# A routed feed-forward by sorted tokens instead of masks, and a new arrangement of one attention's sums and maxima

## The chip, the cores and the metric

The kernel runs on one core of a Trainium2 chip. A core has five engines that run their own instruction streams and meet at semaphores: PE (TensorE, matrix products), DVE (VectorE), ACT (ScalarE), POOL (GpSimd) and SP (SyncE, which only issues transfers). They share an on-chip memory (SBUF) and eight banks of accumulators (PSUM), each 128 partitions by 512 numbers of 32 bits. The metric is the device time of one launch, in microseconds. A difference of less than 0.2% is what a measurement of this kernel can't tell from none.

## The reference

Eight stages follow each other on the same 2048 tokens (4 batches of 512) with 128 features. Each normalizes x, computes something and adds it to x. Two of them are touched. The second stage is a "fast feed-forward" in three copies, q, k and v, followed by an attention without heads:

```python
def _fff(x, node_w, node_b, w1, b1, w2, b2):
    for _ in range(DEPTH):                      # 4 levels, 15 nodes, 16 leaves
        score = einsum('nd,nd->n', xf, node_w[cur]) + node_b[cur]
        cur = 2 * cur + 1 + (score >= 0)
    sel = one_hot(leaf, N_LEAVES)
    hidden_all = relu(einsum('nd,ldh->lnh', xf, w1) + b1[:, None, :])   # 64 wide
    hidden = hidden_all * sel.T[:, :, None]
    return einsum('lnh,lho->no', hidden, w2) + sel @ b2
attn = softmax(einsum('bqd,bkd->bqk', q, k) * scale)
return einsum('bqk,bkd->bqd', attn, v)
```

So each token takes one of 16 small networks (128 to 64 to 128), three times over. The third stage, the "second mixer", is attention with 16 heads of 8 features within each batch, with a projection at the end. Its softmax subtracts each row's maximum.

## The kernel before

x and the normalized h are kept transposed, features on partitions, one bank wide (512 tokens) per batch. fp32 products are two passes on PE each.

**The feed-forward** is dense. For a batch, PE computes all 15 node scores of the three trees at once (`nodes`), DVE turns them into bits (`gates`), and for each of 24 pieces (3 trees by 8 pieces of two leaves) `hidden_chunk` computes the hidden values of two leaves for all 512 tokens and adds `offpath`, a product of the bits with a table that is hugely negative wherever the leaf isn't the token's. ACT and DVE take turns at bias and relu, which makes the others zero, and `out_of` sums over all leaves. The softmax of the batch follows (`attend`, and DVE's chain of maximum, exponent, reciprocal and scaling), then the values. Three batches run in a hardware loop, the fourth is written out, with the normalization and the first q and k of the next stage put beside its products. All weights of the trees are loaded ahead.

**The second mixer** goes batch by batch, in four groups of four heads. PE does two things in turn: `score_for_max`, the scores of a group two ahead, in bf16 parts, into banks 0 and 1, which DVE reduces to maxima (`maximum`, one bank an instruction); and `score`, the transposed scores with the maxima subtracted by three more rows of the stack, into banks 2 and 3, of which ACT takes the exponent. `values` sums over keys, with the denominator in a ninth row. At the end of a group the denominators are turned to tokens (`sum_by_token`, four products), inverted and spread on DVE (`invert_sums`), turned back (`spread_inverse`, four products), multiplied in (`divide_heads`) and projected (`project`). SP moves the parts through DRAM (`bounce`, `stack`, `stack_maxima`).

The order on every engine is the order in which the code is written. What matters for the prediction: an engine does nothing past a wait that isn't met, SP and the queues that it feeds included.

## Time and profile before

| | |
|---|---|
| median of 3 runs | 1277.53 us (1276.95 to 1277.98) |
| the profiled execution | 1279.55 us, span 1277.7 us |
| the feed-forward, from the norm's end to the last values | 43.3 to 313.3 us |
| second mixer, first maxima, then the loop of groups | 313.3 to 337, 337 to 602 us |
| the rest (five more stages) | 602 to 1277.7 us |

Times in the profile count from the start of the span, in microseconds. A row of the timeline has the start, the length, the engine, the line, the operation with output and inputs, a count if several were joined, and in brackets how long the engine had been idle and what ended that. SPq is the issue of a transfer on SP's queue, not the transfer. One clock column gives the TensorE clock granted, as a share of 2.4 GHz; 0.5 is 1.2 GHz.

### The profile page before, as it was taken

The numbers are of one execution on the slowest core, as the hardware profiler recorded it, in microseconds if no ns is written. First come the engines' busy times: TensorE is split into PE (matmuls) and PEld (weight loads), VectorE is DVE, ScalarE is ACT, GpSimd is POOL, SyncE is SP. The second block draws the span as 40 slices with busy tenths as digits, with TensorE's granted clock in tenths as the row PEclk, the third lists the DMA queues.
The fourth block names the chain that finished last, engine by engine and source line by source line (L and its number), as shares of the span: only waits on it lengthen the run. The fifth ranks groups of instructions, "written<-read, shape, count | busy, mean of one in ns | idle before, by whom it ended". The sixth has DMA issues, their size and how long they took to land.

```text
span 1277.7 us, 13121 instructions
## 1 busy us (share of the span) xinstructions
PE 1078.4 (84%) x3938; PEld 490.0 (38%) x3976; DVE 653.5 (51%) x1283; ACT 500.9 (39%) x928; POOL 182.7 (14%) x160
## 2 busy tenths in 40 slices
PE   4898989897889898998956958677777999997677
PEld 2353535354233343333414633222224444442333
DVE  2213131333878787771512335599974555543444
ACT  4322222323256464665402425665652222226510
POOL 9000000000000000000073540266630000000000
PEclk8999999998699999998787989799996999999779
DMA  7600000030021211104013430000000000000001
GB/s 186 211 2 0 0 0 0 1 80 1 20 63 39 63 39 48 34 20 133 3 35 81 122 90 7 1 0 1 0 1 0 1 1 0 0 0 0 1 0 33
DMA packets 60306, 42.05 MB, mean 33 GB/s; under 512 B 17480, under 2 KB 57277, under 8 KB 60164
## 3 DMA queue, kind: packets, MB, share of 16 engines
q1 hardware_dynamic: 57956, 38.74, 11.0%
q0 software_dynamic: 2304, 2.76, 0.7%
q8 instruction: 22, 0.36, 0.1%
q14 instruction: 24, 0.20, 0.1%
HBM read 29.53 MB, written 13.67 MB: 34 GB/s over the span
## 4 chain that ended last, share of the span: by engine, by line
PE 62%; DVE 13%; issue 13%; ACT 8%; SPq 2%; DMA 1%; POOL 1%; DVEq 0%; ACTq 0%; POOLq 0%
PE psum L558 60%; ACT sb_scr L1242 5%; DVE sb_scr L1709 3%; DVE sb_scr L1979 2%; DVE sb_scr L1988 2%; ACT psum L1242 1%; DVE sb_small L1672 1%; PE psum L1014 1%; SPq L339 1%; PE psum L996 0%; DVE sb_x L1592 0%; DVE sb_h L1575 0%; ACT L1242 0%; DVE sb_scr L1613 0%; DVE sb_scr L1612 0%
## 5 line engine op out<-in xcount | busy, mean ns | idle before, releaser
L1242 ACT ACTIVATE sb_scr<-psum 128x512 f32<-128x512 f32 (+3 forms) x632 | 314.2, 536 | 531.6 <-PE psum L558 407.8
L558 PE MATMUL psum<-sb_h,sb_wide 128*128 (+1 forms) x448 | 222.4, 602 | 1.1 <-DVE sb_scr L1642 1.1
L1709 DVE TENSOR_REDUCE sb_scr<-psum 128x1 f32<-128x512 f32 x256 | 163.6, 685 | 41.6 <-PE psum L558 41.3
L558 PE MATMUL psum<-sb_scr,sb_wide 128*128 128x512 f32 x256 | 132.4, 598 | 6.2 <-DVE sb_scr L2050 5.9
L558 PEld LDWEIGHTS psum<-sb_h,sb_wide 128*128 128x128 f32 x448 | 84.9, 194 | 97.6 <-issue 97.2
L558 PE MATMUL psum<-sb_kstack,sb_qstack 96*128 96x512 bf16 x256 | 104.3, 411 | 18.5 <-DVE sb_scr L1709 16.5
L526 POOL DMA_INDIRECT expert_in<-sb_scr x32 | 31.3, 979 | 599.0 <-DVE sb_scr L1874 589.5
L1655 DVE TENSOR_SCALAR sb_scr<-psum,sb_b 128x512 f32<-128x512 f32 x48 | 36.0, 751 | 149.5 <-PE psum L558 139.5
L1242 ACT ACTIVATE sb_scr<-psum,sb_b 128x512 f32<-128x512 f32 x60 | 40.8, 687 | 154.1 <-PE psum L558 149.5
L558 PE MATMUL psum<-sb_wparts,sb_pick 96*128 96x512 bf16 (+1 forms) x192 | 67.1, 406 | 38.8 <-DVE sb_scr L1988 29.1
L545 POOL TENSOR_TENSOR sb_scr<-sb_scr 128x512 f32<-128x512 f32 x64 | 81.0, 1269 | 104.3 <-ACT sb_scr L1242 104.3
L558 PE MATMUL psum<-sb_qstack,sb_kstack 128*128 128x512 bf16 x231 | 89.3, 394 | 1.3 <-ACT sb_scr L1242 0.8
L2044 DVE TENSOR_TENSOR sb_scr<-psum,sb_scr 128x512 f32<-128x512 f32 x64 | 44.2, 691 | 77.1 <-ACT sb_scr L1242 76.6
L1979 DVE TENSOR_TENSOR_SCAN sb_scr<-psum,sb_scr 128x512 f32<-128x512 f32 x64 | 77.9, 1219 | 9.9 <-ACT psum L1242 9.9
L558 PE MATMUL psum<-sb_scr,sb_v 128*32 128x512 f32 x512 | 71.4, 631 | 0.5 <-ACT sb_scr L1242 0.4
L558 PEld LDWEIGHTS psum<-sb_scr,sb_wide 128*128 128x128 f32 x256 | 48.5, 192 | 57.8 <-issue 28.1
L558 PE MATMUL psum<-sb_scr,sb_eye 128*128 128x512 f32 x128 | 66.8, 604 | 0.5 <-DVE sb_scr L1988 0.5
L558 PEld LDWEIGHTS psum<-sb_qstack,sb_kstack 128*128 128x128 bf16 x256 | 25.5, 102 | 82.5 <-ACT sb_scr L1242 55.7
L558 PEld LDWEIGHTS psum<-sb_wparts,sb_pick 96*128 96x128 bf16 x192 | 14.7, 100 | 108.9 <-DVE sb_scr L1988 77.9
L2050 DVE TENSOR_TENSOR sb_scr<-psum,sb_scr 128x512 f32<-128x512 f32 x64 | 44.3, 692 | 8.3
L1575 DVE TENSOR_TENSOR sb_h<-psum,sb_scr 128x512 f32<-128x512 f32 x28 | 19.4, 692 | 56.9 <-ACT sb_scr L1242 56.8
L558 PEld LDWEIGHTS psum<-sb_kstack,sb_qstack 96*128 96x128 bf16 x256 | 25.5, 99 | 54.0 <-DVE sb_scr L1709 34.0
(225 smaller groups left out, 1355.8 us busy)
## 6 DMA issues: line engine op xcount, KB each, us to landing
sb_qstack<-q_bounce SPq DMA_DIRECT2D x48, 96.0 KB
sb_kstack<-k_bounce SPq DMA_DIRECT2D x144, 32.0 KB
expert_in<-sb_scr SPq DMA_DIRECT2D x4, 645.0 KB, 6.6
sb_scr<-expert_in SPq DMA_DIRECT2D x8, 322.5 KB
expert_out<-sb_scr SPq DMA_DIRECT2D x4, 512.0 KB, 6.2
sb_wide<-L_ffn_W SPq DMA_DIRECT2D x2, 1024.0 KB, 7.4
sb_scr<-expert_out SPq DMA_DIRECT2D x8, 256.0 KB, 4.5
q_bounce<-sb_scr SPq DMA_DIRECT2D x12, 128.0 KB, 2.4
```

The source lines that it names most:

```text
L339: sp.dma_start(dst, src).then_inc(sem(group), 16)
L526: nc.gpsimd.indirect_dma_start(out=expert_in, out_offset=bass.IndirectOffsetOnAxis(ap=scatter_at[:, k, t:t + 1], axis=0), in_=h_rows[k][:, ...
L545: nc.gpsimd.tensor_tensor(drive[:, n % RB, :], dtx[:, b, :], bcast_b[:, n % RB, :], ALU.mult).then_inc(sem("drive_ready"), 1)
L558: return nc.tensor.matmul(out_, w, r, start=start, stop=stop, **kw)
L1242: return nc.scalar.activation(out_, in_, func, **kw)
L1575: v.tensor_tensor(h[:, b, :], bank(b % ring), rstd[:, b, :], ALU.mult).then_inc(ln_done, 1)
L1655: v.tensor_scalar(hidden[:, c, :], bank(i % 3), b1[:, t, c:c + 1], 0.0, ALU.add, ALU.max).then_inc(sem("hid_dve"), 1)
L1709: v.reduce_max(headmax[:, g % 2, t, j:j + 1], bank(i % ring), AX.X).then_inc(sem("maxed"), 1)
L1979: v.tensor_tensor_scan(state[:, i % RB, :], bank(4 + i % RD), drive[:, i % RB, :], 0.0, ALU.mult, ALU.add).then_inc(sem("scanned"), 1)
L1988: v.tensor_tensor(read[:, i % 2, :], bank(2 + i % RC), state[:, i % RB, :], ALU.mult).then_inc(sem("read_ready"), 1)
L2044: v.tensor_tensor(prod0[:, r, :], bank(s0 + 1), gact0[:, r, :], ALU.mult).then_inc(sem("prod2_ready"), 1)
L2050: v.tensor_tensor(hid0[:, r, :], bank(4 + e % 2), prod0[:, r, :], ALU.mult).then_inc(sem("hid2_ready"), 1)
```

## The change

**The feed-forward, sorted.** Nodes are scored with tokens on partitions for all batches at once. DVE follows the four levels (`reach0`) to a one-hot leaf for each of 16 tiles of 128 tokens and three trees, PE counts tokens per leaf and the tokens before each one, and DVE makes from it a slot for each token (`slot_at`) in a table of 32 tiles of 128 rows per tree, in which each tile holds tokens of one leaf only, and the leaf of each tile (`leaf_at`). POOL scatters h, turned to rows, to three tables in DRAM (48 indirect transfers, one per tile and tree). Then 24 chunks of four tiles are worked: SP reads the leaf of each tile from memory into a register and loads that leaf's packed weights (128 rows of 193 numbers), and it loads the chunk's rows; PE turns them, computes the hidden values and the outputs; ACT does bias and relu and issues the store; DVE copies. POOL gathers the rows back by `slot_at` (48 more indirect transfers), PE turns q and k, and the softmax runs as before. There is no `offpath` any more, and the tables are cleared at the start by 12 stores that SP issues. The work of the next stage that lay beside the fourth batch's products now lies beside the softmax of batches 1 to 3. Hardware loops in both stages are written out.

SP's part:

```diff
+            def load_leaves(c):
+                for g in range(c * CHUNK, (c + 1) * CHUNK):
+                    if g >= W_RING:
+
+                        sp.wait_ge(sem("tiles0_done"), g // CHUNK - W_RING // CHUNK + 1)
+                    which = sp.value_load(leaf_at[0:1, g:g + 1], min_val=0, max_val=NTREE * LEAVES - 1)
+                    sp.dma_start(w_ring[:, g % W_RING, :], a["tree_rows"][which]).then_inc(w0_loaded[c % len(w0_loaded)], 16)
+
+            def load_chunk(c):
+                f, n = divmod(c, NCHUNK // NTREE)
+                if n == 0:
+                    sp.wait_ge(qk_moved[f], ROWS0)
+                if c >= 4:
+
+                    sp.wait_ge(sem("rows_turned"), c - 3)
+                sp.dma_start(x_rows0[:, c % 4], leaf_rows_in[f][n]).then_inc(stacked[c % 4], 16)
+
+            sp.wait_ge(sem("leaves_known"), 1)
+            for c in range(2):
+                load_leaves(c)
+            for c in range(NCHUNK):
+                load_chunk(c)
+                if c + 2 < NCHUNK:
+                    load_leaves(c + 2)
+
```

POOL's:

```diff
 
 
+            pool.wait_ge(sem("leaves_cleared"), 16 * 4 * NTREE)
+            pool.wait_ge(sem("h_rows_ready"), NB)
+            pool.wait_ge(sem("slots_known"), 1)
+            for f in range(NTREE):
+                for t in range(NT):
+                    nc.gpsimd.indirect_dma_start(
+                        out=leaf_in[f], out_offset=bass.IndirectOffsetOnAxis(ap=slot_at[:, t, f:f + 1], axis=0),
+                        in_=h_rows0[:, t, :], in_offset=None, bounds_check=SLOTS0 - 1, oob_is_err=False).then_inc(qk_moved[f], 16)
+
+            def gather0(f, t, group):
+                nc.gpsimd.indirect_dma_start(
+                    out=tokens0[f][:, t, :], out_offset=None, in_=leaf_out[f],
+                    in_offset=bass.IndirectOffsetOnAxis(ap=slot_at[:, t, f:f + 1], axis=0)).then_inc(group[t // TT], 16)
+
+            def wait_for_tree(f):
+                for r in range(4):
+                    pool.wait_ge(gathered_sem[r], 16 * (NCHUNK // NTREE // 4) * (f + 1))
+
+            wait_for_tree(0)
+            for f in range(NTREE):
+                pool.wait_ge(qk_moved[f], ROWS0)
+            for t in range(NT):
+                gather0(0, t, qk_moved)
+            wait_for_tree(1)
+            for b in range(NB):
+                for t in range(b * TT, (b + 1) * TT):
+                    gather0(1, t, qk_moved)
+                if b == 0:
+                    wait_for_tree(2)
+                for t in range(b * TT, (b + 1) * TT):
+                    gather0(2, t, v_moved)
+
             pool.wait_ge(sem("result_cleared"), 64)
```

PE's part of the chunks, and ACT's:

```diff
+            def turn_rows(c):
+                pe.wait_ge(stacked[c % 4], 16 * (c // 4 + 1))
+                if c >= 2:
+
+                    pe.wait_ge(sem("xT_ready"), c - 1)
+                for j in range(CHUNK):
+                    m = nc.tensor.transpose(psum[:, c % 2, j * P:(j + 1) * P], x_rows0[:, c % 4, j, :], eye[:])
+                m.then_inc(sem("rows_turned"), 1)
+
+            def hidden_tiles(c):
+                pe.wait_ge(sem("xT_ready"), c + 1)
+                if c >= 2:
+
+                    pe.wait_ge(sem("hid_ready"), c - 1)
+                pe.wait_ge(w0_loaded[c % len(w0_loaded)], 16 * CHUNK * (c // len(w0_loaded) + 1))
+                for j in range(CHUNK):
+                    g = c * CHUNK + j
+                    m = mm(psum[0:LEAF_W, 2 + c % 2, j * P:(j + 1) * P], w_ring[:, g % W_RING, 0:LEAF_W],
+                           xT0[:, c % 2, j * P:(j + 1) * P], skip_group_check=True)
+                m.then_inc(sem("hid0_done"), 1)
+
+            def out_tiles(c):
+                pe.wait_ge(sem("hid_ready"), c + 1)
+                if c >= 2:
+
+                    pe.wait_ge(sem("y_ready"), c - 1)
+                for j in range(CHUNK):
+                    g = c * CHUNK + j
+                    m = mm(psum[:, 4 + c % 2, j * D:(j + 1) * D], hidT0[0:LEAF_W + 1, c % 2, j * P:(j + 1) * P],
+                           w_ring[0:LEAF_W + 1, g % W_RING, LEAF_W:LEAF_W + D], skip_group_check=True)
+                m.then_inc(sem("tiles0_done"), 1)
+
+            for c in range(NCHUNK + 2):
+                if c >= 2:
+                    out_tiles(c - 2)
+                if c < NCHUNK:
+                    turn_rows(c)
+                if 1 <= c <= NCHUNK:
+                    hidden_tiles(c - 1)
+
```

```diff
+            def store_chunk(c):
+                act.wait_ge(sem("y_ready"), c + 1)
+                f, n = divmod(c, NCHUNK // NTREE)
+                nc.scalar.dma_start(leaf_rows_out[f][n], y_rows0[:, c % 4].rearrange("p (j d) -> p j d", j=CHUNK)).then_inc(gathered_sem[c % 4], 16)
+
+            for c in range(NCHUNK):
+                act.wait_ge(sem("hid0_done"), c + 1)
+                if c >= 2:
+
+                    act.wait_ge(sem("tiles0_done"), c - 1)
+                for j in range(CHUNK):
+                    g = c * CHUNK + j
+                    m = f(hidT0[0:LEAF_W, c % 2, j * P:(j + 1) * P], psum[0:LEAF_W, 2 + c % 2, j * P:(j + 1) * P], ACT.Relu,
+                          bias=w_ring[0:LEAF_W, g % W_RING, WROW - 1:WROW])
+                m.then_inc(sem("hid_ready"), 1)
+                if c >= 2:
+                    store_chunk(c - 2)
+            for c in range(NCHUNK - 2, NCHUNK):
+                store_chunk(c)
```

`copy_rows_in` and `copy_rows_out` on DVE copy the turned rows and the outputs of a chunk from PSUM.

**The second mixer.** The denominators are spread by one product with a selector (`sumspread`, in place of the two times four), and inverted on ACT as exp(-ln) over the whole bank. The projection of a batch's four groups is done in one go. The maxima have four banks instead of two, and DVE reduces two in one instruction.

```diff
-            def sum_by_token(b, g):
+            def spread_sums(b, g):
                 n = GROUPS * b + g
 
                 pe.wait_ge(sem("head_raw_ready"), n + 1)
-                if not (isinstance(b, int) and n == 0):
-                    pe.wait_ge(sem("head_out_ready"), n)
-                for t in range(TT):
-                    m = mm(psum[:, 5, 4 * t:4 * t + 4], head_raw[:, t * P:(t + 1) * P], sumrow[:], skip_group_check=True)
-                m.then_inc(sem("sums_by_token"), 1)
-
-            def spread_inverse(b, g):
-                n = GROUPS * b + g
...
-                mm(bank(7), woT[:, g, :], head_out, g == 0, g == GROUPS - 1).then_inc(sem("attn_out1"), 1)
+                mm(bank(MISC_BANK), sumspread[:], head_raw).then_inc(sem("sums_spread"), 1)
+
+            def project_heads(b):
+
+                pe.wait_ge(sem("head_out_ready"), GROUPS * b + GROUPS)
+                for g in range(GROUPS):
+                    m = mm(bank(MISC_BANK), woT[:, g, :], head_out(GROUPS * b + g), g == 0, g == GROUPS - 1)
+                m.then_inc(sem("attn_out1"), 1)
```

```diff
+            def invert_sums(b, g):
+                n = GROUPS * b + g
+                act.wait_ge(sem("sums_spread"), n + 1)
+                if not (isinstance(b, int) and n == 0):
+
+                    act.wait_ge(sem("head_out_ready"), n)
+                f(inverse, bank(MISC_BANK), ACT.Ln).then_inc(sem("sums_logged"), 1)
+                act.wait_ge(sem("sums_logged"), n + 1)
+                f(inverse, inverse, ACT.Exp, scale=-1.0).then_inc(sem("inverse_ready"), 1)
...
-            def maximum(b, g, i, ring=2):
-                j, t = divmod(i, TT)
-                dve.wait_ge(sem("scores1"), (GROUPS * b + g) * GTILES + i + 1)
-                v.reduce_max(headmax[:, g % 2, t, j:j + 1], bank(i % ring), AX.X).then_inc(sem("maxed"), 1)
+            def maximum(b, g, k):
+
+                j, t = divmod(2 * k, TT)
+                banks = psum[:, MAX_BANKS[2 * (k % 2)]:MAX_BANKS[2 * (k % 2)] + 2, :]
+                dve.wait_ge(sem("scores1"), (GROUPS * b + g) * GTILES + 2 * k + 2)
+                v.reduce_max(headmax[:, g % 2, t:t + 2, j], banks, AX.X).then_inc(sem("maxed"), 1)
```

On SP, between the loads of `woT` (which end its loads of parameters) and the first `bounce` of the second mixer, there stood before:

```order
L339 DMA sb_woT<-sb_wT 8x128 x15
L397 DMA q_bounce<-sb_scr 16x8x512 [waits kparts_ready]
L398 DMA k_bounce<-sb_scr 16x8x512
L397 DMA q_bounce<-sb_scr 16x8x512
L398 DMA k_bounce<-sb_scr 16x8x512
```

Now the 24 chunks stand there. Of a chunk in the steady part (leaf_in is a tree's table of rows, tree_rows the packed weights):

```order
L435 DMA sb_scr<-leaf_in 128x4x128
L425 TENSOR_LOAD sb_leaf_at [waits tiles0_done]
L425 ISA x2
L426 ISA
L426 DMA sb_scr<-tree_rows 128x193
...
L425 TENSOR_LOAD sb_leaf_at [waits tiles0_done]
L425 ISA x2
L426 ISA
L426 DMA sb_scr<-tree_rows 128x193
L435 DMA sb_scr<-leaf_in 128x4x128
```

Between two loads of rows there are four weights, each with a register read before it, and each behind a wait for `tiles0_done`.

On PE, inside the feed-forward, pieces of q and k followed each other like this:

```order
L558 MATMUL psum<-sb_scr,sb_wide 128x512 [waits hid_act]
L558 MATMUL psum<-sb_h,sb_wide 128x512 [waits hid_act]
L558 MATMUL psum<-sb_scr,sb_offpath 128x512
L558 MATMUL psum<-sb_scr,sb_wide 128x512 [waits hid_dve]
L558 MATMUL psum<-sb_h,sb_wide 128x512 [waits hid_dve]
L558 MATMUL psum<-sb_scr,sb_offpath 128x512
```

Now there stands, once a chunk, outputs of chunk c-2, the turn of chunk c, hidden values of chunk c-1:

```order
L647 MATMUL psum<-sb_scr 128x128 [waits y_ready,hid_ready]
L647 MATMUL psum<-sb_scr 128x128 x3
L776 MATMUL psum<-sb_eye,sb_scr 128x128 [waits xT_ready,stacked0]
L776 MATMUL psum<-sb_eye,sb_scr 128x128 x3
L647 MATMUL psum<-sb_scr 64x128 [waits w0_loaded0,hid_ready,xT_ready]
L647 MATMUL psum<-sb_scr 64x128 x3
```

The products of 512 columns that waited only for ACT and DVE have become products of 128 columns behind a transfer (`stacked`, the rows of a chunk; `w0_loaded`, its weights).

In the second mixer, PE had at the middle of a group (sumrow is the turn of the denominators):

```order
L558 MATMUL psum<-sb_qstack,sb_kstack 128x512 [waits exp1]
L558 MATMUL psum<-sb_kstack,sb_qstack 128x512 [waits maxed]
L558 MATMUL psum<-sb_qstack,sb_kstack 128x512 [waits exp1]
L558 MATMUL psum<-sb_kstack,sb_qstack 128x512 [waits maxed]
L558 MATMUL psum<-sb_sumrow,sb_scr 128x4 [waits head_out_ready,head_raw_ready]
L558 MATMUL psum<-sb_sumrow,sb_scr 128x4 x3
```

and has now

```order
L647 MATMUL psum<-sb_qstack,sb_kstack 128x512 [waits exp1]
L647 MATMUL psum<-sb_kstack,sb_qstack 128x512 [waits maxed]
L647 MATMUL psum<-sb_qstack,sb_kstack 128x512 [waits exp1]
L647 MATMUL psum<-sb_kstack,sb_qstack 128x512
L647 MATMUL psum<-sb_scr,sb_sumspread 128x512 [waits head_raw_ready,max_rows_ready]
```

Only every other of the products for maxima waits, and one product stands where four did.

## Rows read from the trace of the kernel before

**Rows 1.** Page, part 4: the chain that ended last, by engine

```profile
PE 62%; DVE 13%; issue 13%; ACT 8%; SPq 2%; DMA 1%; POOL 1%; DVEq 0%; ACTq 0%; POOLq 0%
```

**Rows 2.** Busy us by window: PE, PEld, DVE, ACT, POOL; then clock, DMA share, GB/s

```profile
43.30:94.80 51.50, 50.19 (x180) 26.65 (x184) 10.45 (x15) 9.22 (x14) 0.12 (x1) 1.00 0.25 85
294.80:313.30 18.50, 12.82 (x33) 5.84 (x34) 5.73 (x17) 5.50 (x13) 0.00 (x0) 0.82 0.00 0
337.00:602.00 265.00, 242.78 (x1343) 96.72 (x1366) 192.88 (x373) 156.45 (x291) 0.00 (x0) 0.96 0.18 53
```

**Rows 3.** Timeline: end of the norm before the feed-forward (start, us, engine, line)

```profile
42.61 0.69 DVE L1575 TENSOR_TENSOR sb_h<-psum,sb_scr 128x512 f32<-128x512 f32 x1 [0.63 <-ACT sb_scr L1242]
```

**Rows 4.** Timeline of the second feed-forward's routing, DVE and PE

```profile
610.90 0.69 DVE L1575 TENSOR_TENSOR sb_h<-psum,sb_scr 128x512 f32<-128x512 f32 x1 [1.03 <-ACT sb_scr L1242]
...
615.23 6.19 PE L558 MATMUL psum<-sb_router,sb_h 128*128 128x16 f32 x32
...
621.92 0.42 DVE L1826 TENSOR_TENSOR sb_scr<-psum,sb_scr 128x256 f32<-128x256 f32 x1
```

**Rows 5.** Timeline, POOL, SP and PE: the scatter and the first load after it

```profile
636.18 1.15 POOL L526 DMA_INDIRECT expert_in<-sb_scr  x1 [589.54 <-DVE sb_scr L1874]
...
675.99 0.98 POOL L526 DMA_INDIRECT expert_in<-sb_scr  x1 [0.30 <-issue]
...
678.25 11.01 SPq L454 DMA_DIRECT2D sb_scr<-expert_in  x3
...
681.74 0.66 PE L996 MATMUL psum<-sb_eye,sb_scr 128*128 128x128 f32 x2 [24.47 <-DMA sb_scr<-expert_in]
```

**Rows 6.** Timeline, SP: a single load of 128 partitions among the experts

```profile
697.49 0.38 SPq L454 DMA_DIRECT2D sb_scr<-expert_in  x1
```

**Rows 7.** Timeline, SP and DVE: eight loads of 256 KB, and the first user

```profile
758.97 4.99 SPq L491 DMA_DIRECT2D sb_scr<-expert_out  x8
...
762.78 0.87 DVE L1911 TENSOR_SCALAR sb_scr<-sb_scr 128x128 f32<-128x128 f32 x4 [5.42 <-DMA sb_scr<-expert_out]
```

**Rows 8.** Timeline, PE: eight fp32 passes of 128 columns, and the step behind

```profile
591.76 1.05 PE L558 MATMUL psum<-sb_eye,sb_scr 128*128 128x128 f32 x8
...
599.41 2.08 PE L558 MATMUL psum<-sb_eye,sb_scr 128*128 128x128 f32 x8 [0.81 <-DVE sb_scr L1724]
...
602.27 2.07 PE L558 MATMUL psum<-sb_scr,sb_woT 128*128 128x512 f32 x2 [0.78 <-DVE sb_scr L1732]
```

**Rows 9.** Timeline: four transposes at either clock, and ACT on 128x128

```profile
298.50 0.66 PE L697 MATMUL psum<-sb_eye,sb_scr 128*128 128x128 f32 x4 [1.64 <-DVE sb_scr L1680]
...
751.89 0.70 ACT L1242 ACTIVATE sb_scr<-psum 128x128 f32<-128x128 f32 x3 [2.18 <-PE psum L558]
...
764.98 1.09 PE L1045 MATMUL psum<-sb_eye,sb_scr 128*128 128x128 f32 x4 [10.46 <-DVE sb_scr L1915]
```

**Rows 10.** Timeline, DVE and PE: softmax steps of a batch, and values

```profile
236.91 3.60 PE L558 MATMUL psum<-sb_scr 128*128 128x512 f32 x8
...
298.36 0.68 DVE L1672 TENSOR_REDUCE sb_small<-psum 128x1 f32<-128x512 f32 x1
...
300.69 0.68 DVE L1672 TENSOR_REDUCE sb_small<-psum 128x1 f32<-128x512 f32 x1
...
307.26 6.12 PE L558 MATMUL psum<-sb_scr 128*128 128x512 f32 x8 [0.69 <-ACT sb_scr L1242]
```

**Rows 11.** Waits of PE, then of ACT, 337 to 602 us

```profile
PE psum L558 <- DVE sb_scr L1709: 14.0, 7, 3.0
...
ACT sb_scr L1242 <- PE psum L558: 93.7, 115, 2.7
ACT sb_scr L1242 <- remote: 20.4, 12, 9.0
```

**Rows 12.** Timeline, PE: one group's project and sum_by_token

```profile
403.24 1.02 PE L558 MATMUL psum<-sb_scr,sb_woT 128*128 128x512 f32 x2
...
410.26 0.95 PE L558 MATMUL psum<-sb_sumrow,sb_scr 128*128 128x4 f32 x8
```

More of the change, by code:

```diff
@@ L1322, in trees @@
+            act.wait_ge(qk_moved[NTREE - 1], ROWS0)
+            for b in range(NB):
+                for k, dst in enumerate((qT0, kT0)):
+                    act.wait_ge(sem("qk_turned"), 2 * b + k + 1)
+                    if b >= 1:
+                        act.wait_ge(sem("scores0"), b * TT)
+                    f(dst, bank(3 + k), ACT.Copy).then_inc(sem("qkv0_ready"), 1)
                 for t in range(TT):
@@ new lines, in _ @@
+            dve.wait_ge(sem("nodes0"), 1)
+            st = Steps("leaf_step", 0, 19)
+            HT = NT // 2
+            st.did(v.tensor_scalar(gates0.rearrange("p (k c) n -> p k (c n)", k=2), psum[:, 0:2, 0:HT * 48], 0.0, None, ALU.is_ge))
+            st.then(lambda: v.tensor_copy(reach0[0][:, :, 1], gates0[:, :, 0]))
+            st.did(v.tensor_scalar(reach0[0][:, :, 0], gates0[:, :, 0], -1.0, 1.0, ALU.mult, ALU.add))
+            for level in range(1, DEPTH):
+                here, of = reach0[level - 1], reach0[level].rearrange("p c (n two) -> p c n two", two=2)
+                st.then(lambda: v.tensor_tensor(of[:, :, :, 1], here, gates0[:, :, 2 ** level - 1:2 ** (level + 1) - 1], ALU.mult))
+                st.wait()
+                m = v.tensor_tensor(of[:, :, :, 0], here, of[:, :, :, 1], ALU.subtract)
+                if level < DEPTH - 1:
+                    st.did(m)
@@ new lines, in maxima_batch @@
+                        if (g, kt) == (2, 0) and not last:
+                            values_by_token(b + 1)
+                            place_values(b + 1, 0)
+                            place_values(b + 1, 1)
+                        if (g, kt) == (3, 0):
+                            if not first:
+                                add_attention(b - 1)
+                            if not last:
+                                place_values(b + 1, 2)
+                        if kt == 3 and (g < 2 or not last):
+                            cut_maxima(*ahead)
@@ L1774, in _ @@
             dve.wait_ge(sem("cleared"), N_CLEARED)
             for g in range(2):
[L1776 to L1778 removed]
+                for k in range(GPAIRS):
+                    maximum(0, g, k)
+                    if g == 0 and k == 2:
                         values_by_token(0)
```

714 lines of the change are left out of this document (356 added, 358 removed).

## The prediction

> **What bounds the kernel now.** I read the chain of waits first: PE holds 62% of it [rows 1]. The busy times by window then say where. In the feed-forward PE is busy 50.19 of 51.50 us of a batch's products at full clock [rows 2], so its time is its number of products, and removing products can shorten it. It runs from the norm's last row at 43.3 [rows 3] to the end of the values at 313.3 [rows 2, 10]: 270 us. The second mixer's groups take 265 us, PE busy 242.8, DVE 192.9, ACT 156.5 [rows 2]. So both parts of the change work on the path, and the question is what paces the new feed-forward, since its products are few.
>
> **Part 1: routing and the first scatter.** 36 passes of scores: 32 such passes of the second feed-forward took 6.19 us at half clock [rows 4]; 5.5 us for a mixed clock, so 49. DVE's elements cost 0.42 us for 256 and 0.69 for 512 [rows 4], so 0.96 for 768. Gates 0.96, then nine steps of 48 to 384 elements, 3.1: leaves at 53. Counts on PE 1.8. Then one step of 768, one sum of it and four small ones, 2.8; place, product, sum and cast, 3.3: slots at 61. POOL starts 0.9 later. The clears of the tables (6.3 MB) and SP's parameters lie beside all this. An indirect transfer costs (675.99 - 636.18)/31 = 1.28 us of POOL [rows 5]. The 16 of tree q end at 82.5. Before, the first load after a scatter was issued 1.3 us after the scatter's end (675.99 + 0.98 to 678.25) [rows 5]: 84. The scatters of k and v (41 us) and most gathers lie beside the chunks.
>
> **Part 2: 24 chunks.** Their order makes a ring with no slack. SP may load the weights of chunk c+2 only when the outputs of chunk c-1 are done; the rows of chunk c+1 stand behind these four loads on SP; PE turns chunk c+1 before the hidden values of chunk c; and the outputs of chunk c need these. All four buffers for rows and all three for weights don't help, since SP's order ties them. One turn of the ring, T:
>
> - SP, four tiles: a load of 128 partitions costs 0.38 us and a gap, 0.45 [rows 6]. Before each stand one TENSOR_LOAD and three ISA instructions, which no row shows. Below, they are free, 0. Above, each read is a round trip like the smallest transfer I can bound, the first rows 3.5 us after issue [rows 5] less 1.6 for its bytes, 1.9. I take 0.6, nearer to the free end, since it moves four bytes and SP's rows show gaps of hundredths elsewhere: 4 x 1.05 = 4.2.
> - The rows: 322 KB were used 3.49 us after issue [rows 5], 512 KB 3.8 us after [rows 7]. For 256 KB 3.2.
> - Turn of four tiles: 0.66 us at full clock, 1.09 at half [rows 9].
> - Hidden values and outputs, eight passes each: 1.05 less the overlap, 1.0, or 1.95 at half [rows 8].
> - Relu: four instructions at 0.70/3 [rows 9], 0.9. ACT's store comes after them; DVE's copies have a chunk of time. Both are off the ring.
> - Four handoffs at 0.1: a step with a divide of 0.69 between took 0.78 [rows 8].
>
> Full clock: 0.4 + 4.2 + 3.2 + 0.65 + 1.0 + 0.9 + 1.0 = 11.35 us. Half clock 13.7. PE would work about a quarter of it; stretches in which it waited much had the half clock before (0.82 in the last softmax [rows 2]). T = 13.
>
> The first ones: rows of chunk 1 issued at 84 + 4.6, used at 92; the first outputs at 98. From there 21 full turns, and 7 us for the last two chunks: 105 + 21 T = 378.
>
> **Part 3: softmax.** A batch: turn q and k, two copies and the first scores, 3 to 4.8 us. DVE's step repeats every 300.69 - 298.36 = 2.33 us [rows 10], four make 9.3. Last turn and copy 1.7. Values 3.60 or 6.12 us [rows 10]. That is 17.6 to 22; 20. Four make 80. The norm, q and k of the next mixer cost 6 products before; now they and DVE's two cuts lie in this serial chain: 12. Gathers of v for batch 0 (a store's landing, 4 x 1.28 and a landing, about 10 us after the last output) come before its values. Sum 92, so the stage ends at 470. Against 313.3: **+157**. Behind SP's last chunk are the experts' table, needed only at a scatter far on, and the trip of q and k of the next mixer through DRAM; that one has the fourth batch's 20 us of softmax as cover, and I cost it at nothing. If it needed more, the rest would be added once.
>
> **Part 4: second mixer.** Per group `sum_by_token` (0.95, 0.81 up to the next start) and `spread_inverse`, eight passes like those of [rows 8], 0.89, go; one product of 0.86 comes (the projection's pair is 1.02 with overlap [rows 12]). Sixteen groups: -13.4. PE waited 14.0 us for the maxima [rows 11]; four banks should remove most. A pair costs DVE about what two did, 1.2 to 1.3, so that engine gains only the 0.7 of the inverse. ACT gets two more of 0.6 a group, 19 us; it has 114 us of idle time [rows 11], but its two banks of scores make PE wait for a part. -13.4 - 12 + 5: **-20**. Ends: all of ACT's addition shows, +6; all of PE's 22 us without work go, -36.
>
> **Sum.** The profiled execution took 1279.55 us for a span of 1277.7, the median of the runs is 2.0 below. 1279.55 + 157 - 20 = 1416.5; as a median **1414**. The change breaks even where 105 + 21 T + 92 - 20 = 313.3, T = 6.5. With free register reads and full clock throughout T = 8.95, the softmax 80 and the mixer -36, it is 1278 - 313 + 105 + 188 + 80 - 36 = 1302. With reads of 1.9 at half clock T = 18.9: about 1540.
>
> The Trainium skill (Runtime: NRT & Kernel Launch, "The ~15µs preamble/postamble breakdown") puts a TENSOR_LOAD of the launch at about 1.3 us, for registers from HBM, and says that it is several registers' worth at about 200 ns each. No row here shows one. By 1.3 in place of my 0.6 the sum would be 59 us more.
>
> **Rivals.**
> 1. *The reads stall SP fully.* Each register read blocks SP for a round trip of 1.2 to 1.4 us. The serial order speaks for it, since the load needs the value; against it, a read is shorter than a transfer. T = 15.8, +59: 1473. The rule just quoted, read as it stands for one register, would give about this.
> 2. *The reads are nearly free,* and the ring runs at 10 us. For it: SP's other instructions leave gaps of only hundredths between transfers. 1414 - 63: 1351.
> 3. *Faster.* The loads get ahead, because the waits on `tiles0_done` are met before SP comes to them. Then POOL paces: the last scatter ends at 62 + 48 x 1.28 + 1.3 = 125, tree v's eight chunks at 4.5 us follow, 164, softmax 92: 256, which is -57, and with the mixer's -20 the time is 1200. It decides at T = 6.5. For it: PE's work in a chunk is 2.7 to 5 us and SP's 4.6. Against it: the ring as written has the landing of the rows in every turn, which alone is half of 6.5.
> 4. *The mixer gains nothing,* since ACT's two instructions sit between exponents: 1434. It is in the range and has no weight of its own.
>
> **How the numbers follow.** Forecast 0.54, rival 1 0.16, rival 2 0.19, rival 3 0.10, break-even by chance 0.01. Rivals 1 and 2 are slower than before too, so slower 0.89, same 0.01 (within 0.2%, what a measurement can't tell), faster 0.10. The forecast's own range is T from 11.4 to 14.6, 1380 to 1448. The range of 1310 to 1490 holds it, rival 1 and nearly all of rival 2; outside are rival 3, the very free reads and reads above 1.4 us.
>
> **What would show it.** Right: in the chunks PE idle about three quarters, its waits ended by the load of a chunk's rows, a period of 13 us repeated 21 times; SP's four weights spaced about 1.05 us; granted clock mostly 0.5 there; first scatter at 62 and first turn at 87; the last values near 470. In the mixer the waits of PE for the maxima below 5 us, and groups nearer 15 than 16.4 us. Wrong: loads of rows issued before the outputs of two chunks earlier end, a period below 8 us, PE waiting for POOL's scatter in place of SP's loads, or softmax batches above 25 us.

## Result and profile after: 1477 us against 1277, and where the 200 us are

The changed kernel takes 1476.7 us (median of 4 runs, 1473.64 to 1479.15), the kernel before on the same chip 1277.24 us (1274.47 to 1277.98, 4 runs): ratio 1.1565, 95% interval 1.1537 to 1.1593. The forecast was 1414 in a range of 1310 to 1490.

Three marks, all on DVE, cut both profiled executions in the same places: the fourth batch's values added to x, the last row of the next norm, and the end.

| | before | after | difference |
|---|---|---|---|
| to the values of batch 3 (first feed-forward) | 313.4 | 533.2 | +219.8 |
| to the last row of the next norm (second mixer) | 300.5 | 284.6 | -15.9 |
| to the end | 663.8 | 656.8 | -7.0 |
| span | 1277.7 | 1474.6 | +196.9 |

The marks themselves, of before and of after, from the timelines of DVE:

```profile
313.42 0.69 DVE L1592 TENSOR_TENSOR sb_x<-psum,sb_x 128x512 f32<-128x512 f32 x1 [8.01 <-PE psum L558]
613.95 0.69 DVE L1575 TENSOR_TENSOR sb_h<-psum,sb_scr 128x512 f32<-128x512 f32 x1 [0.63 <-ACT sb_scr L1242]
```

```profile
533.16 0.69 DVE L1726 TENSOR_TENSOR sb_x<-psum,sb_x 128x512 f32<-128x512 f32 x1 [3.55 <-PE psum L647]
817.81 0.69 DVE L1709 TENSOR_TENSOR sb_h<-psum,sb_scr 128x512 f32<-128x512 f32 x1 [0.63 <-ACT sb_scr L1353]
```

The chain that ended last, by engine (it answers to [rows 1]: PE's part fell from 62 to 46%, and SP's queue and the DMAs came in), and the one group of PE that holds the new wait, columns as on the page (busy us, mean ns, idle us before it and the releaser):

```profile
PE 46%; issue 16%; DVE 12%; ACT 9%; SPq 8%; DMA 5%; another core or an unknown queue 3%; POOL 1%; DVEq 0%; ACTq 0%; POOLq 0%
...
L776 PE MATMUL psum<-sb_eye,sb_scr 128*128 128x128 f32 x96 | 26.7, 433 | 223.9 <-DMA sb_scr<-leaf_in 223.9
```

26.7 us of turning rows cost 223.9 us of idle time, all ended by the load of a chunk's rows. The windows of the changed kernel show the stages: routing, the first two chunks, the other chunks, softmax, the mixer (PE, PEld, DVE, ACT, POOL busy us; clock; DMA share; GB/s). They answer to [rows 2]:

```profile
43.30:90.80 47.50, 16.53 (x93) 13.64 (x93) 13.90 (x23) 2.54 (x5) 19.45 (x20) 0.58 0.28 83
90.80:140.00 49.20, 6.16 (x24) 4.73 (x24) 1.38 (x2) 1.12 (x4) 27.91 (x29) 0.53 0.21 66
140.00:440.40 300.40, 113.87 (x457) 91.22 (x457) 29.74 (x46) 25.78 (x92) 18.93 (x20) 0.51 0.25 70
440.40:533.20 92.80, 58.99 (x177) 27.78 (x178) 32.18 (x79) 31.56 (x68) 26.76 (x29) 0.84 0.28 78
533.20:808.80 275.60, 251.18 (x1193) 73.49 (x1192) 194.59 (x257) 176.90 (x329) 0.00 (x0) 0.94 0.19 54
```

In the chunks PE works 38% of the time at a granted clock of 0.51. One turn of the ring, PE and SP of the changed kernel (start, us, engine, line):

```profile
200.55 2.08 PE L647 MATMUL psum<-sb_scr 65*128 65x128 f32 x8 [1.21 <-ACT sb_scr L1353]
203.36 3.66 SPq L426 DMA_DIRECT2D sb_scr<-tree_rows  x4
207.06 0.43 SPq L435 DMA_DIRECT2D sb_scr<-leaf_in  x1
210.00 1.12 PE L776 MATMUL psum<-sb_eye,sb_scr 128*128 128x128 f32 x4 [7.38 <-DMA sb_scr<-leaf_in]
...
214.23 2.08 PE L647 MATMUL psum<-sb_scr 65*128 65x128 f32 x8 [1.21 <-ACT sb_scr L1353]
217.04 4.01 SPq L426 DMA_DIRECT2D sb_scr<-tree_rows  x4
```

Outputs end at 202.6, SP asks for the four weights from 203.4 to 207.0, then for the rows, which land 2.9 us later, and only then PE turns. From one output to the next 13.68 us.

That ring was forecast. This was not: a stretch in which SP's instructions took 0.70 us each, whatever they were. Three pieces of the chain of waits of the changed kernel between the loads of chunk 2's weights, and of the same lines when SP runs freely:

```profile
92.86 0.70 SPq L425
93.55 0.70 issue
94.25 0.70 SPq L425
...
134.61 0.27 SPq L425
134.91 0.15 SPq L425
135.06 0.05 issue
```

In the first three, every piece is 0.70 us, the work of an instruction and the pause before the next alike; later the same line takes 0.27, 0.15 and hundredths. So four weight loads took 24.50 us (from 90.06) where 3.66 is usual. ScalarE was late in the same stretch: the first relu could start when the hidden values ended at 118.5 and started at 123.7, with nothing in the profile that released it:

```profile
116.52 1.97 PE L647 MATMUL psum<-sb_scr 128*64 128x128 f32 x8
...
123.71 1.12 ACT L1353 ACTIVATE sb_scr<-psum,sb_scr 64x128 f32<-64x128 f32 x4 [65.70 <-remote]
```

It came twice more: the turn at 265.35 was followed by the next at 286.26, not 13.7 us later, and softmax batch 1 ran from 461.28 to 495.43, 34 us where the others took 18 to 21. In that batch DVE's row reads:

```profile
468.83 0.49 DVE L1844 TENSOR_SCALAR sb_scr<-sb_scr,sb_small 128x512 f32<-128x512 f32 x1
482.34 0.69 DVE L1838 TENSOR_REDUCE sb_small<-psum 128x1 f32<-128x512 f32 x1 [13.03 <-remote]
```

All three begin beside POOL's indirect transfers (65.6 to 127.2, 257.6 to 277.3, 443.3 to 478.2), in each of which they follow one another every 1.25 to 1.28 us. They don't end with them at once: in the first and the third the last late start, at 133.5 and 482.3, came 4 to 6 us after the last transfer's instruction had ended.

### The profile page after: what moved, and what is told of

It reads as the page before. It is cut to its first block, busy times and chain, and to the rows that moved or that the text cites. A ratio compares the mean times of both kernels' runs of the same rounds, so it can differ in the third digit from the quotient of the medians.

```text
span 1474.6 us, 12629 instructions
## 1 busy us (share of the span) xinstructions
PE 1006.3 (68%) x3624; PEld 467.4 (32%) x3624; DVE 636.8 (43%) x1137; ACT 511.9 (35%) x1008; POOL 275.8 (19%) x256
## 3 DMA queue, kind: packets, MB, share of 16 engines
q1 hardware_dynamic: 73424, 56.98, 13.4%
## 4 chain that ended last, share of the span: by engine, by line
PE 46%; issue 16%; DVE 12%; ACT 9%; SPq 8%; DMA 5%; another core or an unknown queue 3%; POOL 1%; DVEq 0%; ACTq 0%; POOLq 0%
PE psum L647 43%; ACT sb_scr L1353 6%; DMA sb_scr<-leaf_in 4%; SPq L425 3%; SPq L426 3%; DVE sb_scr L1873 2%; DVE sb_scr L2123 2%; PE psum L776 2%; DVE sb_scr L2132 1%; ACT psum L1353 1%; POOL leaf_in L580 1%; SPq L370 1%; PE psum L1125 0%; DVE sb_scr L1747 0%
## 5 line engine op out<-in xcount | busy, mean ns | idle before, releaser
L1353 ACT ACTIVATE sb_scr<-psum 128x512 f32<-128x512 f32 (+2 forms) x648 | 322.6, 537 | 512.7 <-PE psum L647 370.4
L776 PE MATMUL psum<-sb_eye,sb_scr 128*128 128x128 f32 x96 | 26.7, 433 | 223.9 <-DMA sb_scr<-leaf_in 223.9
L1873 DVE TENSOR_REDUCE sb_scr<-psum 128x2 f32<-128x1024 f32 x128 | 154.3, 1223 | 43.7 <-PE psum L647 43.1
L647 PE MATMUL psum<-sb_scr 128*64 128x128 f32 (+2 forms) x416 | 113.2, 446 | 37.2 <-ACT sb_scr L1353 29.6
L647 PE MATMUL psum<-sb_h,sb_wide 128*128 (+1 forms) x256 | 123.3, 605 | 0.0
L647 PEld LDWEIGHTS psum<-sb_scr 128*64 128x64 f32 (+2 forms) x416 | 84.7, 265 | 60.1 <-ACT sb_scr L1353 39.5
L585 POOL DMA_INDIRECT sb_wide<-leaf_out,sb_slot_at x48 | 45.6, 949 | 305.4 <-DMA leaf_out<-sb_scr 161.3
L647 PE MATMUL psum<-sb_scr,sb_wide 128*128 128x512 f32 x160 | 85.7, 631 | 9.6 <-DVE sb_scr L2194 6.1
L2188 DVE TENSOR_TENSOR sb_scr<-psum,sb_scr 128x512 f32<-128x512 f32 x64 | 44.2, 691 | 76.0 <-ACT sb_scr L1353 75.6
L647 PEld LDWEIGHTS psum<-sb_h,sb_wide 128*128 128x128 f32 x256 | 49.8, 195 | 63.3 <-issue 63.3
L580 POOL DMA_INDIRECT leaf_in<-sb_scr,sb_slot_at x48 | 47.4, 987 | 46.5 <-DVE sb_slot_at L1804 32.2
```

What stands on the lines that cost most here:

```text
L580: nc.gpsimd.indirect_dma_start(out=leaf_in[f], out_offset=bass.IndirectOffsetOnAxis(ap=slot_at[:, t, f:f + 1], axis=0), in_=h_rows0[:, t, ...
L585: nc.gpsimd.indirect_dma_start(out=tokens0[f][:, t, :], out_offset=None, in_=leaf_out[f], in_offset=bass.IndirectOffsetOnAxis(ap=slot_at[: ...
L647: return nc.tensor.matmul(out_, w, r, start=start, stop=stop, **kw)
L776: m = nc.tensor.transpose(psum[:, c % 2, j * P:(j + 1) * P], x_rows0[:, c % 4, j, :], eye[:])
L1353: return nc.scalar.activation(out_, in_, func, **kw)
L1873: v.reduce_max(headmax[:, g % 2, t:t + 2, j], banks, AX.X).then_inc(sem("maxed"), 1)
```

## Experiments

Each run is compared with the kernel before on its own chip. The ratios have a 95% interval, except that of e3, which is a single run. Traces show one execution each; where two of them are compared, their difference holds what single runs differ by.

**e1: rows asked for earlier.** SP's order of chunks alone:

```
-            for c in range(NCHUNK):
-                load_chunk(c)
-                if c + 2 < NCHUNK:
-                    load_leaves(c + 2)
+            for c in range(3):
+                load_chunk(c)
+            for c in range(NCHUNK):
+                if c + 2 < NCHUNK:
+                    load_leaves(c + 2)
+                if c + 3 < NCHUNK:
+                    load_chunk(c + 3)
```

> The changed kernel, with one thing moved on SP: the rows of chunk c+3 are asked for right behind the weights of chunk c+2, and no longer behind the weights of the chunk after them. Theory (the ring): a chunk took 13.7 us since SP's four weight loads (4.5 us with the wait) and the landing of the rows (3 us) stood between the outputs of one chunk and the turn of the next. With rows early only PE's own work and the relu are left: turn 1.1, hidden values 2.0, relu and its handoffs 1.2, outputs 2.0, so 6.3 us at half clock. 21 turns at 7.4 less: about 155 us off 1477, 1320. Rival (SP or the landing of the weights paces the chunks): the period stays above 10 us, and the time above 1400. The gaps of 7 to 8 us between SP's loads near 90 to 134 us should stay, since the indirect scatters still run there.

Measured 1304.48 us, ratio 1.0197 (1.0133 to 1.0261). PE of e1 in a turn:

```profile
165.49 1.06 PE L779 MATMUL psum<-sb_eye,sb_scr 128*128 128x128 f32 x4
166.48 1.97 PE L650 MATMUL psum<-sb_scr 128*64 128x128 f32 x8
169.66 2.08 PE L650 MATMUL psum<-sb_scr 65*128 65x128 f32 x8 [1.21 <-ACT sb_scr L1356]
```

No wait for rows is left, only the relu's 1.21 us. The turns from 134.41 to 182.65 are 9 periods of 5.4 us, and some of them run at the full clock, which the forecast of 6.3 did not count: 172 us gone, not 155. The ring of the prediction is what the kernel lost its time to. The slow stretch stayed, as expected: SP's four loads from 91.16 took 25.34 us, and another such stretch lies at 184 to 198, beside the gathers of tree q, which began at 178.31.

**e2: leaf numbers read before the wait.**

```
-                for g in ...:
-                    sp.wait_ge(sem("tiles0_done"), ...)
-                    which = sp.value_load(leaf_at[0:1, g:g + 1], ...)
-                    sp.dma_start(w_ring[...], a["tree_rows"][which])
+                which = [sp.value_load(leaf_at[0:1, g:g + 1], ...) for g in ...]
+                sp.wait_ge(sem("tiles0_done"), ...)
+                for g in ...:
+                    sp.dma_start(w_ring[...], a["tree_rows"][which[...]])
```

> The changed kernel, with one thing moved on SP: the four leaf numbers of a chunk are read into registers ahead of the wait for the outputs, and not each in front of its load. Theory: a read with its address costs SP 0.70 us (loads 1.10 us apart, 0.40 of it the load), it stands in the ring four times, so the period falls from 13.7 to 10.9 us and the time by 22 x 2.8 = 62 us, to 1415. Rival (the reads lie beside the landing of the weights and cost nothing): period and time stay, 1477.

Measured 1426.96 us, ratio 1.1145 (1.1099 to 1.1191), so 0.042 of 1281 less than the changed kernel, 54 us (62 expected). SP's four loads now take 1.88 us in place of 3.66:

```profile
222.79 1.88 SPq L426 DMA_DIRECT2D sb_scr<-tree_rows  x4
224.72 0.43 SPq L435 DMA_DIRECT2D sb_scr<-leaf_in  x1
```

The period from 148.23 to 239.70 is 11.4 us, from 266.93 to 367.61 11.2, so reading early took 2.4 us out of the ring, 0.6 for each read, where 2.8 was expected.

**e3: chunks begin only when all scatters have ended.**

```
+            for f in range(NTREE):
+                sp.wait_ge(qk_moved[f], ROWS0)
             for c in range(2):
                 load_leaves(c)
```

> The changed kernel, but SP begins with weights and rows only when all 48 scatters have ended (about 129 us), and not when those of tree q have. Theory (the indirect scatters of GpSimd hold up the other engines): the second and third turn come about 5 and 15 us behind the one before, as in the steady part, and not 25 us; the fourth turn is near 173 us in place of 155, and the time is about 18 us more, 1495. Rival (the slow start is the first pass through SP's instructions, whatever POOL does): the 25 us steps remain, the fourth turn is near 205 us and the time near 1527.

A single run: 1501.44 us (1495 expected, rival 1527). SP of e3 behind the wait:

```profile
138.19 0.43 SPq L435 DMA_DIRECT2D sb_scr<-leaf_in  x1
139.39 3.64 SPq L426 DMA_DIRECT2D sb_scr<-tree_rows  x4
143.08 0.44 SPq L435 DMA_DIRECT2D sb_scr<-leaf_in  x1
153.22 3.66 SPq L426 DMA_DIRECT2D sb_scr<-tree_rows  x4
```

The same loads that had taken 24.50 us take 3.64, and turns follow at 141.44, 146.19, 159.86 and 173.81. The rival had the fourth turn near 205. So the first pass through the instructions isn't slow in itself; it is slow beside the scatters. The long turn beside the gathers stayed (284.65 to 305.41).

**e7: one indirect transfer at a time.** Behind each scatter of k and v, and each gather of tree q, a wait for it:

```
                         ...).then_inc(qk_moved[f], 16)
+                    if f >= 1:
+                        pool.wait_ge(qk_moved[f], 16 * (t + 1))
```

> The changed kernel, but GpSimd waits for each scatter of k and v to land before it issues the next, and so for each of the 16 gathers of tree q: one indirect transfer under way at a time in place of a dense row of them, 1.28 us apart. Their number and bytes stay. e3 showed that the slow starts belong to the indirect transfers. Theory (the dense row of transfers is what slows the other engines' instructions): no 0.70 us steps on SP, second turn near 96 us, third near 110, no long turn near 265; 31 + 7 us less, 1439. Rival (each indirect transfer slows what runs beside it, however spaced): the slow spells last as long as the scatters do, now over 100 us, and the time is 1477 or more.

Measured 1439.51 us, ratio 1.1277 (1.1206 to 1.1348). POOL of e7, and PE beside it:

```profile
87.41 0.97 POOL L580 DMA_INDIRECT leaf_in<-sb_scr,sb_slot_at  x1 [2.10 <-DMA leaf_in<-sb_scr,sb_slot_at]
90.87 0.97 POOL L580 DMA_INDIRECT leaf_in<-sb_scr,sb_slot_at  x1 [2.49 <-DMA leaf_in<-sb_scr,sb_slot_at]
...
93.39 1.12 PE L779 MATMUL psum<-sb_eye,sb_scr 128*128 128x128 f32 x4 [3.89 <-DMA sb_scr<-leaf_in]
...
107.08 1.12 PE L779 MATMUL psum<-sb_eye,sb_scr 128*128 128x128 f32 x4 [7.38 <-DMA sb_scr<-leaf_in]
```

The same number of transfers, the scatters mostly 3 to 3.5 us apart (at most 4.5), the gathers 2.7 to 3.7: the second turn at 93.4 and the third at 107.1, where the changed kernel had 115.5 and 141.0. So it is not each transfer that slows the others but the dense row of them. Softmax batch 1, whose gathers were left dense, still took 34 us (values of the first two batches at 419.48 and 453.60).

**e5: all of SP's order and PE's.** e1 and e2 together, and on PE the turn of a chunk ahead of the outputs:

```
+                if c < NCHUNK:
+                    turn_rows(c)
                 if c >= 2:
                     out_tiles(c - 2)
-                if c < NCHUNK:
-                    turn_rows(c)
```

> The changed kernel with three things moved: rows asked for two chunks earlier (as in e1), leaf numbers read ahead of the wait (as in e2), and on TensorE the turn of chunk c ahead of the outputs of chunk c-2, so that it fills the wait for the relu. In e1 the period was 5.1 to 6.0 us: 6.0 where the granted clock is half and PE waits 1.2 us for the relu, 5.1 to 5.3 where it is full and PE waits 1.3 us for rows. Theory: with the turn in the relu's place PE has 5.1 us of work at half clock and the period falls to SP's own work for a chunk, four loads at 1.10 and one at 0.45, 4.9 us: 21 x 0.7 = 15 us less than e1, ratio to the kernel before near 1.008. Rival (the slow spells beside the indirect transfers hold what is left, and the rest moves little): 1.015 to 1.02, as e1.

Measured 1295.25 us, ratio 1.0125 (1.0059 to 1.0191). The turns from 207.02 to 247.56 are 8 periods of 5.07 us, near SP's own 4.9. But the third, fourth and fifth turn stood at 95.1, 119.9 and 139.1, one at 185.6 was followed by the next at 201.6, and the second softmax batch took 32 us. The interval reaches over the theory's 1.008 and most of the rival's range; the trace is with the first for the period and with the rival for what was left.

**e8: e5, with the indirect transfers in pairs.** Two scatters or gathers, then a wait for both, for k, v and all gathers:

```
+                    if f >= 1 and (t + 1) % 2 == 0:
+                        pool.wait_ge(qk_moved[f], 16 * (t + 1))
...
+                if (t + 1) % 2 == 0:
+                    pool.wait_ge(group[t // TT], landed)
```

> e5 (rows early, leaf numbers early, turn ahead of outputs) with the new mixer, and GpSimd's indirect transfers of k and v and all gathers issued in pairs: two, then a wait until both have landed. One at a time took 3.1 to 3.5 us each in e7, dense ones 1.28, so pairs should cost about 2.3 each. Theory (slow spells come from the dense row of transfers): none of the three spells of e5 (turns at 95, 120, 139; 186 to 202; the second softmax batch of 32 us in place of 20). Chunks 5.1 us each from 91: last turn 208 in place of 248, then four softmax batches of 20 us: the last values at 301 in place of 354, ratio 0.97 to 0.975, and so faster than e4. The mixed bound: scatters of v end near 160, before chunk 16 needs them. Rival (two under way are enough to slow the rest): ratio 1.00 to 1.01.

Measured 1242.84 us, ratio 0.9732 (0.9685 to 0.978): faster than the kernel before, and the fastest of all. Scatters of k and SP of e8:

```profile
92.85 0.97 POOL L583 DMA_INDIRECT leaf_in<-sb_scr,sb_slot_at  x1 [2.49 <-DMA leaf_in<-sb_scr,sb_slot_at]
94.13 0.97 POOL L583 DMA_INDIRECT leaf_in<-sb_scr,sb_slot_at  x1 [0.31 <-issue]
98.45 0.97 POOL L583 DMA_INDIRECT leaf_in<-sb_scr,sb_slot_at  x1 [3.34 <-DMA leaf_in<-sb_scr,sb_slot_at]
```

```profile
92.45 1.88 SPq L426 DMA_DIRECT2D sb_scr<-tree_rows  x4
94.38 0.48 SPq L435 DMA_DIRECT2D sb_scr<-leaf_in  x1
97.34 2.37 SPq L426 DMA_DIRECT2D sb_scr<-tree_rows  x4
```

No set of four loads takes over 2.4 us from 86 us on. The last turn is at 202.8, and the values of batch 3 are added at 289.7 (301 expected): 64 us earlier than in e5 (353.7), and 24 us earlier than in the kernel before. The pairs are the only difference from e5, but these are two single executions; by the medians, 1295.25 and 1242.84, it is 52 us, and by the ratios 50. One wait for the scatters is left: the first turn of tree k stands 6.9 us. PE fills up in the middle of the chunks, 45.79 of 60 us at a granted clock of 0.59, where the changed kernel had 38% at 0.51:

```profile
120.00:180.00 60.00, 45.79 (x212) 38.77 (x212) 14.52 (x21) 11.49 (x42) 24.54 (x26) 0.59 0.70 196
```

**e9: one at a time, then pairs.**

> As e8, but the scatters of k and v and the gathers of tree q go one at a time, and only the last 32 gathers in pairs. Scatters then end near 85 + 32 x 3.2 = 187 us, so tree v's rows (chunk 16, asked for at about 171) come 16 us late, tree k's (asked at 123, there at 137) 14 us late. Theory: no slow spells, but these waits: 16 us behind e8, ratio 0.985. Rival (pairs still slow the rest): e9 is the faster of the two.

Measured 1282.47 us, ratio 1.0028 (1.0002 to 1.0054), slower than expected by 0.018. No slow stretch, so the rival falls, but waiting cost more than I had said. PE waited 21.5 us for tree k's rows (14 said) and 18.5 us for tree v's (16 said), which were asked for at 196.0, behind the scatters' end. The 16 gathers of tree q then began at 196.81, mostly 3 to 4 us apart, with all others behind them. The values of batch 3 came at 337.2, 47 us later than in e8 and not 16.

**e4: the new mixer on the kernel before.** The dense first feed-forward stays; selector sums, logarithm and exponential, four banks of maxima, and one projection for each batch replace the old parts.

```
-                for t in range(TT):
-                    m = mm(psum[:, 5, 4 * t:4 * t + 4], head_raw[:, t * P:(t + 1) * P], sumrow[:], ...)
+                mm(bank(MISC_BANK), sumspread[:], head_raw)
...
-                v.reduce_max(headmax[:, g % 2, t, j:j + 1], bank(i % ring), AX.X)
+                v.reduce_max(headmax[:, g % 2, t:t + 2, j], banks, AX.X)
```

> The kernel before with its dense first feed-forward, and the second mixer of the changed kernel (selector sums on TensorE, logarithm and exponential on ScalarE, four banks of maxima, one projection per batch, loops written out). Theory: all that the changed kernel gained behind the feed-forward comes from the mixer: 297.6 to 284.7 us from the last values to the last row of the next norm, and 666.8 to 656.8 behind it, 23 us in sum: 1254. Rival (the 10 us behind the norm come from what else changed, such as places in SBUF): only 13 us, 1264. The prediction had 20.

Measured 1262.62 us, ratio 0.9876 (0.983 to 0.9921): 16 us less by the ratio, 19 by the medians. From values to norm 284.5 us (before 300.5), as in the changed kernel; from there to the end 657.1 (before 663.8). The expectation had 297.6 and 666.8 for before, since it took the norm's second row, at 610.9, for its last, which is at 613.95; the sum of 23 us isn't touched by it. So both parts, 22.7 us, come with the mixer, without the sorted feed-forward, and the rival falls. The dense feed-forward ended 4.3 us later than in the run before (317.7), at a granted clock of 0.96 in place of 0.98, which is the difference between 22.7 and 18.4 us of span.

**e6: e4 with two single banks of maxima.**

```
-                banks = psum[:, MAX_BANKS[2 * (k % 2)]:MAX_BANKS[2 * (k % 2)] + 2, :]
-                v.reduce_max(headmax[:, g % 2, t:t + 2, j], banks, AX.X)
+                v.reduce_max(headmax[:, g % 2, t, j:j + 1], bank(MAX_BANKS[i % 2]), AX.X)
```

> e4 (dense first feed-forward, new mixer) with the maxima as before: one bank for each maximum, two banks in turn, 512 elements an instruction. The rest of the new mixer stays. Theory: four banks took PE's waits for maxima from 14.0 to 6.3 us, so without them the stretch from the last values to the last row of the next norm grows from 284.5 by 8 us, the ratio from 0.988 to 0.994. Rival (the gain is in the removed products alone): 284.5 stays within 2 us. Rival (the four banks are the gain): the whole 16 us go.

Measured 1266.0 us, ratio 0.991 (0.9885 to 0.9935). From values to norm 291.5 us, 6.9 more than e4. PE's waits for the maxima, in the kernel before over this stretch, in e4 and in e6 (us in total, times, longest):

```profile
PE psum L558 <- DVE sb_scr L1709: 16.5, 14, 3.0
```

```profile
PE psum L566 <- DVE sb_scr L1736: 6.3, 11, 1.5
```

```profile
PE psum L566 <- DVE sb_scr L1734: 12.1, 21, 1.3
```

So by these stretches some 7 of the mixer's 16 us belong to the four banks and 9 to the rest: the sums, the projection and the loop written out, which no run takes apart. Both rivals fall by the traces; the intervals of the two ratios overlap and don't tell e4 from e6 by themselves.

## Why the prediction was right, and where its terms were not

The sign, the ring and the size of a turn were right. The forecast was 63 us low all the same: 1476.7 is outside its own 1380 to 1448 and inside 1310 to 1490 only, a range that was made wide for the cost of a register read, and the read cost what I had said. That the wide range held is luck. Rival 1's 1473, which lies nearest to the time, was not what happened: it wanted a turn of 15.8 us. One sign that I had named for being wrong came, a softmax batch above 25 us (batch 1, 34 us), and the last values stood at 533 and not near 470.

- **Part 1, the start.** First scatter at 65.6 (62 said), first turn at 90.8 (87). 4 us.
- **Part 2, the ring.** 13.7 us a turn over 19 undisturbed ones, exactly the half-clock sum; I took 13 for a clock between, and the granted clock over the chunks was 0.51. 14 us. e1 took the wait of the rows away and with it 172 us: the order on SP is shown as the cause. The cost of a register read with its address, the least known term, was 0.70 us by the spacing of the loads (1.10 less 0.40) and 0.6 by e2; I had 0.6. SP's first piece of it, the TENSOR_LOAD by the order of the code, is 0.27 us. This piece is nearer to the 200 ns for a register (the Trainium skill, Runtime: NRT & Kernel Launch, "Instruction fetch mechanics") than to the 1.3 us of the launch's whole TENSOR_LOAD (the same page, "The ~15µs preamble/postamble breakdown"); here the register came from SBUF, and the trace decides.
- **Part 2, what failed.** I had written that the scatters of k and v "lie beside the chunks", and costed that at nothing. They did lie beside them, and slowed them: the end of the first outputs came 25 us late beyond the start's 4, SP woke 6 us late from the wait behind them (126.96 to 133.5), and the turn beside the gathers of tree q was 7 us long. The stage of chunks ended at 440.4 and not 378, 62 us: 4 + 14 + 38, 5 more in the last two chunks (from 428.3 to 440.4, where I had 7), and 1 of rounding. The term that was mis-sized is this cover: 0 said, about 38 measured. e7 got 37 us back by spacing alone, some 7 of them beside the gathers of tree q.
- **Part 3, softmax.** 92.8 us against 92, but by luck. Batches 0, 2 and 3 took 20.9, 19.9 and 17.9 us with the next norm and q, k among them: the 12 us I added for these cost nothing, since PE waits in every step. In their place stood 14 us of batch 1's slow stretch, which the same row of transfers explains and the prediction had nowhere.
- **Part 4, the mixer.** -15.9 against -20. PE's busy time from values to norm fell from 271.2 to 258.6, 12.6 us (13.4 said). Its idle time fell by only 3.4 (7 said, 12 less ACT's 5). The windows from values to norm, before and after:

```profile
313.40:614.00 300.60, 271.20 (x1407) 105.54 (x1431) 218.83 (x422) 167.23 (x309) 0.00 (x0) 0.93 0.17 49
```

```profile
533.20:817.80 284.60, 258.56 (x1208) 76.16 (x1206) 197.42 (x261) 184.08 (x341) 0.00 (x0) 0.95 0.18 52
```

  Waits for maxima went from 16.5 us over this stretch (14.0 in the loop of groups alone [rows 11]) to 6.1, but the scores now wait 8.3 us for ACT's exponentials (2.3 before; ACT has 16.9 us more to do), and two waits for DVE's sum into x (4.0) are new. PE's waits in the mixer of the changed kernel:

```profile
PE psum L647 <- ACT sb_scr L1353: 8.3, 13, 1.4
PE psum L647 <- DVE sb_scr L1873: 6.1, 10, 1.5
PE psum L647 <- DVE sb_x L1890: 4.0, 2, 2.0
```

  "Below 5 us" for the maxima was missed by 1.1. The groups came 14.7 us apart, from 15.6 by the same marks before (the first and the last product on the denominators), so "nearer 15" held.
- **Behind the mixer.** -7 us that I had not foreseen. They came in e4 (-6.7) and e6 (-6.3) too, and so with the new mixer. PE's 1604 products there took 532.1 us before and 526.9 after, at a mean clock of 0.90 and 0.91. The kernel before varies by up to 13 us between its own runs (1270.17 to 1282.95, 1% and not the 0.2% named at the start), so a part may be chance; why a mixer should shorten what follows stays open.
- **Break-even.** I had it at a period of 6.5 us. e1 had 5.4 and was still 2% slower, since the slow stretches stayed; e8 has 5.1 without them and is 2.7% faster. Rival 3, the loads that get ahead, is what e8 is, though it takes SP's order and POOL's pace to get there.

What slows the other engines beside a dense row of indirect transfers is not settled. Shown are: SP's instructions at 0.70 us, whatever they are; ScalarE, DVE and SP starting 5 to 13 us after what they waited for; none of it when the transfers come singly or in pairs. It doesn't set in at once: the first eight weight loads, from 69.59 beside the scatters of tree q, took 1.2 us each, and SP's first step of 0.70 came at 89.3, 24 us after the first scatter. The DMA engines were not full (share 0.21 from 90.8 to 140, against 0.70 in e8's chunks), so their bandwidth as a whole isn't it. Nor do the records show instructions being fetched: the page of the changed kernel has queues for that (q8 and q14), and in the first slow stretch, from 88 to 134 us, all packets are of two others (none is of q8 or q14 from 257 to 287 either; packets, MB, share of the engines' time):

```profile
q0 software_dynamic: 1024, 2.10, 13.8%
q1 hardware_dynamic: 1632, 0.92, 7.3%
```

Whether semaphore traffic waits behind the transfers, or something else that they share, stays open. So does what the pairs change, the number under way or the pace: the last scatter of tree q landed 3.5 us after its start (84.15 to 87.63), so about three are under way in a dense row, an estimate, and three with a wait were not tried. And all of this was seen while the profiler recorded, so that its part in it, if it has one, isn't known.

## What to carry to other kernels

Where an engine issues loads in order, read the order as a ring: find the load that stands behind a wait which only the use of that load's successor ends. Moving one line of SP's code gave back 172 of 200 us, though there were four buffers all along. And "lies beside other work" is a claim to test: look in the trace of before for the same kind of transfer beside the same engines. Here there was one, which I overlooked. Beside the 32 scatters of the second feed-forward (636.2 to 677.0), DVE adds a batch's result to x as soon as PE's products end, at 650.00 for one batch; for the next they end at 657.3, and DVE starts 3.2 us late, 24 us after the first scatter:

```profile
655.28 1.98 PE L558 MATMUL psum<-sb_scr,sb_shared_down 128*128 128x512 f32 x4 [0.37 <-issue]
660.49 0.69 DVE L1857 TENSOR_TENSOR sb_x<-psum,sb_x 128x512 f32<-128x512 f32 x1 [5.26 <-remote]
```

It doesn't give the price (the same step was 4 us late in the changed kernel, 6.5 in e4 and on time in e6), but it says that "beside" isn't free.

## What the runs showed of the hardware

- Dense indirect transfers of POOL, every 1.28 us, slow the instruction streams of SP, ScalarE and DVE: 0.70 us for each SP instruction in place of 0.02 to 0.34, and starts 5 to 13 us late. In pairs with a wait (2.0 to 3.1 us each, by e8's starts) or singly (2.7 to 4.5 us in e7) they don't. From e5 to e8 that was worth 50 us of the time by the ratios.
- Reading a number from SBUF into a register on SP and using it as an address costs 0.6 to 0.7 us of SP. Read ahead of a wait, four of them took 2.4 us less of each turn in e2 and the four loads 1.88 us in place of 3.66.
- PE's granted clock: 0.51 where PE was busy 38% of 300 us, 0.59 at 76% of 60 us. In e1's chunks it changed within single turns: eight passes took 2.08 us in some and 1.16 in others.
- One maximum over two banks, 1024 elements, takes DVE 1.22 us, little less than two of 512 at 0.68. What four banks bought was fewer waits of PE; DVE's own work on the maxima fell from 163.6 to 154.3 us (256 and 128 instructions).
